# Score operands laid out through a scratch in HBM, with the two heads of a pair in the two row halves of the array

## The diff under test

The features of `tok` are turned once (4 transposes of `xp`, whose columns GpSimd has put in another order), and Q and K are projected straight into the turned form. ScalarE writes the high part, VectorE the low part, and SyncE stores both to a scratch in HBM and reads them back into `QS` and `KS` in the layout that the scores want, with 16 reads of 128 KB per stage and sequence. Heads b and b + 8 form a pair: one sits in partitions 0 to 63, the other in 64 to 127, and each matmul of the scores contracts over 64 rows. The ring takes a pair at a time in banks 0 and 1, the turned scores a pair at a time in banks 2 and 3, and each next pair waits until both banks are read. The causal masks are added once per head and bank, over both blocks. `turn_parts`, the repeats, the head mask and the copies out of PSUM are gone. The slots of the ring and of the turned scores are spread anew over the same 54 slots.

```diff
-RING = [("S", 0), ("S", 1), ("S", 2), ("S", 3), ("S", 4), ("S", 5), ("M", 0), ("S", 6), ("S", 7), ("S", 8), ("S", 9),
-        ("M", 1), ("S", 10), ("S", 11), ("S", 12), ("S", 13), ("M", 2), ("S", 14), ("S", 15), ("M", 3)]
-RING_SLOT = [*range(19), 20]
-TURNED_SLOT = [7, 8, 9, 10, 12, 13, 14, 15, 17, 18, 19, 20, 21, 22, 23, 24]
+RING = [("S", 0), ("S", 1), ("S", 2), ("M", 0), ("S", 3), ("S", 4), ("M", 1), ("S", 5), ("S", 6), ("M", 2), ("S", 7),
+        ("M", 3)]
+RING_SLOT = [0, 2, 4, 6, 7, 9, 11, 12, 14, 16, 17, 20]
+TURNED_SLOT = [8, 10, 13, 15, 18, 20, 23, 25]
...
-ATT_TURN_SLOT = [22, 23, 24, 25, 26, 27, 28, 29]
-TOK_TURN_SLOT = [36, 38, 39, 44, 46, 48, 49, 51]
...
+    OPERANDS = ("x", "q", "k")
+    Q_SIDE = {"tok": "x", "att": "q"}
+    K_SIDE = {"tok": "x", "att": "k"}
+    split_dram = {o: nc.dram_tensor(f"split_{o}", [2, 2, HD, NB, S], F32).ap() for o in OPERANDS}
...
-        xq_parts = sb("xq_parts", [P, T, NB, 5, 2 * HD], F32R)
-        k_parts = sb("k_parts", [P, T, NB, 4, 2 * HD], F32R)
-        unsplit = sb("unsplit", [P, T, D])
+        xp = sb("xp", [P, T, D])
+        high = {o: sb(f"high_{o}", [P, C2, S], F32R) for o in OPERANDS}
+        low = {o: sb(f"low_{o}", [P, C2, S], F32R) for o in OPERANDS}
         QS = {s: sb(f"QS_{s}", [P, NB, S], F32R) for s in ("tok", "att")}
-        KS = {s: sb(f"KS_{s}", [P, NB, 2, S], F32R) for s in ("tok", "att")}
+        KS = {s: sb(f"KS_{s}", [P, NB, S], F32R) for s in ("tok", "att")}
         blockmax = sb("blockmax", [P, 3, H])
-        negmax = sb("negmax", [P, T, H])
+        negmax = sb("negmax", [P, T, G, 2, P // 2])
...
+            def part(o, i, lag):
+                for level, (tile, ready) in enumerate(((high[o], high_ready[o]), (low[o], low_ready[o]))):
+                    after_apart(sp, ready, count(i, lag, 1, 1))
+                    sp.dma_start(split_dram[o][level].rearrange("r d b q -> (d b) r q"), tile[:].bitcast(F32)
+                                 ).then_inc(parted[o], DMA)
+
+            def stack(s, i, lag):
+                for half in range(2):
+                    b0, b1 = half * NB // 2, (half + 1) * NB // 2
+                    for r in range(2):
+                        for level in range(2):
+                            rows = slice(r * 64 + level * 32, r * 64 + level * 32 + 32)
+                            src = split_dram[Q_SIDE[s]][level, r, :, b0:b1, :].rearrange("d (a b) q -> d a (b q)", a=1)
+                            sp.dma_start(QS[s][rows, b0:b1, :].rearrange("p b q -> p (b q)").bitcast(F32),
+                                         src.to_broadcast([HD, 2, (b1 - b0) * S])).then_inc(stacked[s][half], DMA)
+                    if half == 0 and s == "att":
+                        after_apart(sp, parted["k"], count(i, lag, PARTED, PARTED))
+                    for r in range(2):
+                        for level in range(2):
+                            rows = slice(r * 64 + level * 32, r * 64 + level * 32 + 32)
+                            src = split_dram[K_SIDE[s]][:, r, :, b0:b1, :].rearrange("l d b q -> d l (b q)")
+                            sp.dma_start(KS[s][rows, b0:b1, :].rearrange("p b q -> p (b q)").bitcast(F32), src
+                                         ).then_inc(stacked[s][half], DMA)
+
+            part("x", 0, 0)
+            sp.wait_ge(parted["x"], PARTED)
+            stack("tok", 0, 0)
...
+                if att:
+                    part("q", i, 1)
+                    part("k", i, 1)
+                    after_apart(sp, parted["q"], count(i, 1, PARTED, PARTED))
+                    if routed:
+                        after_apart(sp, scores, run_count("att", i - 1, NB, NB))
+                    stack("att", i, 1)
+                if tok:
+                    part("x", i + 1, 0)
+                    after_apart(sp, parted["x"], count(i, 0, PARTED, 2 * PARTED))
+                    after_apart(sp, scores, run_count("tok", i, NB, NB))
+                    stack("tok", i + 1, 0)
...
+            def order(i):
+                after_apart(pool, gathered, count(i, 0, T * DMA, T * DMA))
+                after_apart(pool, x_turned, count(i, 0, 1, 0))
+                pool.tensor_copy(xp[:].rearrange("p t (r d j) -> p (t r) d j", r=2, d=HD),
+                                 xg[:].rearrange("p t (r j d) -> p (t r) d j", r=2, d=HD)).then_inc(x_ordered, 1)
...
-            def stack(s, i, m, k):
-                after(act, turned[s], count(i, 0, 2 * G, m + 1))
-                b = 2 * (m // 2)
-                src = bank[k].rearrange("p (b q) -> p b q", b=2)
-                for r in range(2):
-                    ins = act.activation(KS[s][:, b:b + 2, r, :], src, ACT.Copy, scale=headmask[:, r:r + 1])
-                ins.then_inc(stacked[s][0], 1)
...
-            def repeat(parts, places, who):
-                flat = parts[:].rearrange("p t b l w -> p (t b) l w")
-                for src, dst in places:
-                    ins = act.activation(flat[:, :, dst, :], flat[:, :, src, :], ACT.Copy)
-                ins.then_inc(who, 1)
+            def split_x(i):
+                after(act, x_turned, count(i, 0, 1, 1))
+                after(act, parted["x"], count(i, 0, PARTED, 0))
+                leave(high["x"][:], 7).then_inc(high_ready["x"], 1)
+
+            def split(o, bias, k, i, who):
+                after(act, who, count(i, 1, 1, 1))
+                after(act, parted[o], count(i, 1, PARTED, 0))
+                for r in range(2):
+                    ins = act.activation(high[o][:, r, :], bank[k][:, r * S:(r + 1) * S], ACT.Identity,
+                                         bias=bias[:, r:r + 1])
+                ins.then_inc(high_ready[o], 1)
...
+                for r in range(2):
+                    h = 2 * index + r
+                    if s == "tok":
+                        src, dst = bank[r].rearrange("p (t k) -> p t k", t=T), blockmax[:, 0:T, h]
+                    else:
+                        src, dst = bank[r][:, P:].rearrange("p (b k) -> p b k", b=3), blockmax[:, :, h]
+                    dve.tensor_reduce(dst, src, AX_X, ALU.max).then_inc(maxed, 1)
...
-            def stack(s, i, m, k):
-                after(dve, turned[s], count(i, 0, 2 * G, m + 1))
-                dve.tensor_copy(QS[s][:, m - 1:m + 1, :], bank[k].rearrange("p (b q) -> p b q", b=2)
-                                ).then_inc(stacked[s][1], 1)
+            def split_x(i):
+                after(dve, high_ready["x"], count(i, 0, 1, 1))
+                after(dve, parted["x"], count(i, 0, PARTED, 0))
+                dve.tensor_tensor(low["x"][:], bank[7].rearrange("p (c q) -> p c q", c=C2),
+                                  high["x"][:].bitcast(F32), ALU.subtract).then_inc(low_ready["x"], 1)
+
+            def split(o, bias, k, i):
+                after(dve, high_ready[o], count(i, 1, 1, 1))
+                after(dve, parted[o], count(i, 1, PARTED, 0))
+                for r in range(2):
+                    ins = dve.scalar_tensor_tensor(out=low[o][:, r, :], in0=bank[k][:, r * S:(r + 1) * S],
+                                                   scalar=bias[:, r:r + 1], in1=high[o][:, r, :].bitcast(F32),
+                                                   op0=ALU.add, op1=ALU.subtract)
+                ins.then_inc(low_ready[o], 1)
...
+            def project_turned(k, w, srcT, who):
+                for r in range(2):
+                    for c in range(C2):
+                        ins = pe.matmul(bank[k][:, r * S:(r + 1) * S], w[:, c, r * P:(r + 1) * P], srcT[:, c, :],
+                                        start=(c == 0), stop=(c == C2 - 1))
+                ins.then_inc(who, 1)
...
-            def turn_parts(s, i, m, k, left):
-                if left:
-                    turn_left(pe, s, i, 0, left - 1)
-                parts = xq_parts if s == "tok" or m % 2 else k_parts
-                for b in range(2):
-                    block_of = 2 * (m // 2) + b
-                    for t in range(T):
-                        first_place = 1 if parts is xq_parts and m % 2 == 0 else 0
-                        src = parts[:, t, block_of, first_place:first_place + 4, :].rearrange("p l w -> p (l w)")
-                        ins = pe.transpose(bank[k][:, b * S + t * P:b * S + (t + 1) * P].bitcast(F32R), src, identr[:])
-                ins.then_inc(turned[s], 1)
...
                 if n in RING_SLOT:
                     place = RING_SLOT.index(n)
                     kind, index = RING[place]
-                    tile = bank[place % 2]
-                    before_kind, before_index = RING[place - 2]
-                    if before_kind == "S":
-                        after(pe, maxed, run_count(s, i, H, before_index + 1 - (H if place < 2 else 0)))
-                    else:
-                        after(pe, negT_ready, run_count(s, i, G, before_index + 1 - (G if place < 2 else 0)))
+                    pairs_before = sum(k == "S" for k, _ in RING[:place])
```

(124 more changed lines are left out.)

181 lines of the change are left out of this document (71 added, 110 removed).

## The computation

```python
h = tok_ref(x)                       # B=16 sequences, S=256, D=256, 16 heads of 16
    x = emb[V]
    scores = einsum('bqhd,bkhd->bhqk', qh, qh) / sqrt(hd)      # no projections, no mask
    attn = softmax(scores); ctx = attn @ qh; x1 = LN(x + ctx @ w_o)
    LN(x1 + relu(x1 @ w1 + b1) @ w2 + b2)
h = h + attn_ref(layernorm(h))       # Q, K, V projections, causal softmax, summed over heads, @ WO
h = h + ffn_ref(layernorm(h))        # top-1 routing to 8 experts, capacity N/8
```

## The kernel as it stood

| | |
|---|---|
| Time, median of 3 runs | 1698.87 us (1696.86 to 1701.6) |
| Span of the profiled execution | 1696.6 us |
| Its own time busy: TensorE / its weight loads / VectorE / ScalarE / GpSimd | 86% / 67% / 50% / 44% / 22% |
| Chain that ended last | TensorE 54%, issue 13%, GpSimd 11%, VectorE 10%, DMA 4%, ScalarE 4% |
| L1141 (once per turn of the loop, two instructions) | x32, starts from 189.8 to 1408.2 us, so one turn takes 81.2 us |
| L1016, the transposes of `turn_parts` | 64 per steady turn, mean 0.257 us, overlapping |
| L997, one projection (8 instructions) | 1.9 us |
| L756, row maximum of one head, mean | 0.622 us |
| L575, exponential of one head, mean | 0.543 us |
| L1037 after waits, 1027.08 to 1030 us | the same `tok` score pair shows 0.80 us where it shows 0.50 us elsewhere |

### Its profile

One profiled execution on the slowest core, in us unless ns is written; L12 is line 12 of the kernel. 1 busy time (PEld: TensorE's weight loads), 2 busy tenths in 40 slices (PEclk: granted clock), 3 DMA queues, 4 the chain that ended last, 5 costly groups with the idle time before them and its releaser, 6 DMA issues.

```text
span 1696.6 us, 33064 instructions
## 1 busy us (share of the span) xinstructions
PE 1458.6 (86%) x10193; PEld 1136.4 (67%) x10193; DVE 855.8 (50%) x2276; ACT 742.9 (44%) x1484; POOL 369.7 (22%) x1184
## 2 busy tenths in 40 slices
PE   1779898989998989898989898989898683999898
PEld 1567676777676767676867676767677562566565
DVE  1445565655556565656565656665656352122121
ACT  1436363636364645455554545454546241211211
POOL 2121121313131312222222222213122211011011
PEclk9989999999999999999999999999999876999999
DMA  8000000000000000000000000000000202222420
GB/s 210 8 7 4 11 8 13 11 8 11 6 7 6 8 6 8 6 7 6 8 6 8 6 7 6 8 6 14 0 14 0 60 1 81 71 80 67 143 72 1
DMA packets 39952, 42.83 MB, mean 25 GB/s; under 512 B 13781, under 2 KB 34769, under 8 KB 39920
## 3 DMA queue, kind: packets, MB, share of 16 engines
q1 hardware_dynamic: 34176, 30.69, 6.2%
q0 software_dynamic: 5744, 11.73, 2.7%
HBM read 30.95 MB, written 16.91 MB: 28 GB/s over the span
## 4 chain that ended last, share of the span: by engine, by line
PE 54%; issue 13%; POOL 11%; DVE 10%; DMA 4%; ACT 4%; POOLq 2%; SPq 2%; ACTq 0%; DVEq 0%
PE bank L1208 7%; PE bank L997 7%; PE bank L1252 7%; PE bank L1110 7%; PE bank L1065 4%; PE bank L1080 4%; PE bank L1037 3%; PE bank L1016 3%; DMA scaled<-in_L_ffn_b_dram 3%; PE bank L1055 2%; DVE stats L732 2%; POOL corr L471 2%; POOL corr L473 2%; PE bank L990 2%; POOL corr L472 2%
## 5 line engine op out<-in xcount | busy, mean ns | idle before, releaser
L756 DVE TENSOR_REDUCE blockmax<-bank 128x2 f32<-128x512 f32 (+1 forms) x512 | 313.6, 622 | 221.6 <-PE bank L1037 117.4
L575 ACT ACTIVATE prob<-bank 128x512 f32<-128x512 f32 (+1 forms) x512 | 274.3, 543 | 298.3 <-PE bank L1065 146.8
L1037 PE MATMUL bank<-KS_tok,QS_tok 128*128 128x256 f32 x512 | 128.0, 339 | 56.2 <-DVE blockmax L756 55.1
L1037 PE MATMUL bank<-KS_att,QS_att 128*128 128x128 f32 (+1 forms) x512 | 145.5, 346 | 5.5 <-DVE blockmax L756 5.5
L1037 PEld LDWEIGHTS bank<-KS_tok,QS_tok 128*128 128x128 f32 x512 | 83.3, 201 | 90.0 <-DVE blockmax L756 70.8
L689 ACT ACTIVATE hid<-bank,mb_sb 128x512 f32<-128x512 f32 x64 | 44.0, 687 | 206.0 <-PE bank L1240 206.0
L1016 PE MATMUL bank<-identr,xq_parts 128*128 128x128 f32 x800 | 105.4, 257 | 31.8 <-ACT xq_parts L614 21.9
L1208 PE MATMUL bank<-feats,w_sb 128*128 128x256 f32 x512 | 127.1, 392 | 1.1 <-ACT feats L672 1.1
L567 ACT ACTIVATE negmaxT<-bank 4x256 fp32r<-4x256 f32 (+1 forms) x128 | 53.2, 415 | 169.1 <-PE bank L1045 169.1
L1110 PE MATMUL bank<-w_sb,hid 128*128 128x256 f32 x512 | 121.3, 380 | 1.0 <-issue 1.0
L1058 PE MATMUL bank<-negmaxT,identr 128*128 128x512 f32 x256 | 119.1, 465 | 2.8 <-ACT negmaxT L567 0.9
(11 more groups left out here) (198 smaller groups left out, 2739.1 us busy)
## 6 DMA issues: line engine op xcount, KB each, us to landing
w_sb<-in_L_ffn_W_dram SPq DMA_DIRECT2D x8, 1024.0 KB, 6.9
expert_slots<-h1b POOLq DMA_DIRECT2D x1, 4160.0 KB, 19.3
xe<-expert_slots SPq DMA_DIRECT2D x8, 520.0 KB, 3.8
out_dram<-h2row SPq DMA_DIRECT2D x16, 256.0 KB, 2.1
feats<-in_L_ffn_W_dram SPq DMA_DIRECT2D x4, 1024.0 KB, 5.9
mw<-in_L_ffn_W_dram SPq DMA_DIRECT2D x4, 1024.0 KB, 8.7
w_sb<-in_L_tok_w_dram SPq DMA_DIRECT2D x2, 1024.0 KB, 12.4
scaled<-in_L_ffn_b_dram SPq DMA_DIRECT2D x8, 128.0 KB, 7.5
```

Source lines behind the costliest of these rows:

```text
L575: act.activation(prob[:, g % 2, r, a:], bank[2 + h % 2][:, a:], ACT.Exp, scale=SCALE).then_inc(probs, 1)
L756: dve.tensor_reduce(dst, src, AX_X, ALU.max).then_inc(maxed, 1)
L1037: ins = pe.matmul(tile[:, col:col + keys], QS[s][:, h // 2, t * P:(t + 1) * P], KS[s][:, h // 2, h % 2, 0:keys], start=True, stop=not causal)
```

## Timing with the edit

The edit cost 8.2% of the run time.

The changed kernel takes 1835.89 us (median; 1832.79 to 1841.62) against 1698.09 us before, a ratio of 1.082 (95% interval 1.079 to 1.085). It is 138 us slower; 1640 was forecast.

The account below looks back on a forecast made before the run. TensorE was taken to carry most of the chain of waits, with little slack behind it; net 4 us per turn, 64 us over 16 turns, less a few at the start, gave 1640 us, range 1555 to 1725.

Parts of the forecast that it names:

- The sum was taken at the upper clock: Whole turn: net gain 4 us per turn, 64 us over 16 turns; lower clock named only in the slower case.
- its way to the other side: Whole turn: late small reads, pairs waiting for both banks, lower clock; turn 3 us longer, 1745 us; chance of slower 0.25.
- Ahead of the h1 turn TensorE only waits longer.: Before the turn of the normalised h1: normalisations keep their length, so TensorE's saved work becomes waiting.
- 3.5 us gained behind the x1 turn: After the turn of the normalised x1, where work is dense: 3.5 us gained per turn.
- 2.5 us gained between the first att score and the `w_o` projection: Between the first att score and the ctx and w_o steps: 2.5 us gained per turn.
- The route from the h1 turn to the first att score, 14 us instead of 12.2: Copy, projections 3.9, splits 1.5, store 2.1, reads 3 to 5 us: some 14 us, 2 us lost.
- A pair of heads 1.1 us instead of 2.1: Att scores on TensorE: row halves run at the same time, saving 8 us over eight pairs.
- Most of TensorE's saving doesn't reach the end.: Whole turn: about 16 us of TensorE's 81.2 us go, but little reaches the end; net 4 us.
- A few us more at the start for the first store and read.: Start of the kernel: the first store and read take a few us off the 64 us gain.
- Pairs that wait for both banks: Score pairs, part of the slower case: pairs wait for both banks; that case's turn grows by 3 us, chance 0.25.

Follow-up runs that it names:

- the one-head kernel with fixed operands: The kernel before, with operands laid out once at the start and the part transposes and their copies left out of the loop: 1636.68 us, ratio 0.963.

## Review

### Why the prediction was wrong

The main cause of the 138 us: with less work on TensorE between the same waits, the chip granted it the lower clock for a good part of each turn. The granted clock fell from 0.98 to 0.81 over the stretch from 300 to 1300 us of the two kernels. Three rows of that stretch: the kernel before, the changed kernel, and the changed kernel with useless matmuls put into its waits. The columns are window, length, busy time of TensorE, weight loads, VectorE, ScalarE and GpSimd, clock, DMA share, GB/s:

```profile
300.00:1300.00 1000.00, 909.70 (x7098) 731.27 (x7090) 606.60 (x1630) 523.95 (x1071) 249.00 (x854) 0.98 0.03 7
300.00:1300.00 1000.00, 809.23 (x5447) 556.60 (x5449) 465.27 (x1457) 347.15 (x777) 239.59 (x795) 0.81 0.23 70
300.00:1300.00 1000.00, 898.58 (x6562) 590.78 (x6560) 513.08 (x1591) 375.85 (x847) 260.16 (x866) 0.98 0.26 77
```

What shows that the clock is a cause and no mere symptom is the third kernel: with useless matmuls in its waits (some 11 us of work per turn) it took 1737.5 instead of 1835.9 us: a turn of the loop went from 89.0 to 81.9 us, and the clock in the loop from 0.81 to 0.98. The part of the same filling for which the kernel before has a wait (36 of the 52 matmuls) made that kernel 0.4% slower. The second cause is the way through HBM: with the att operands laid out once at the start, and their stores and reads left out of the loop, the changed kernel took 1776.9 us, 4.1 us less per turn. With all operands laid out once and the waits filled it took 1681.2 us and 79.0 us per turn, 1% less than before. A third part lies ahead of the steady turns: of the 138.7 us by which the profiled span grew, 21.8 us come before the first mark of the loop.

The Trainium skill, page "TensorE: Matmul & The Clock Gate", section "Part 1: The HAM clock gate", says that "the default state is throttled, and activity releases the throttle". By that rule the filling should raise the clock, and in both kernels it did (0.81 to 0.98, and 0.98 to 1.00). The same page of the Trainium skill tells, in the section "A second HAM failure mode: psum-queue depth-cycling", of a kernel in which TensorE idles shortly between groups of matmuls and its clock goes up and down. The traces agree: ahead of the turn of the normalised h1, where no wait of the changed kernel is longer than 1.31 us, the clock was 0.65 on average, and 1.00 once the same waits were filled.

Step by step:

- **The sum was taken at the upper clock.** The prediction added up a turn 4 us shorter (77.2 us) with nothing in the sum for the clock; it named the lower clock only in its way to the other side, as a part of 3 us per turn. Filling the waits gave back 7.1 us per turn. This is the step that failed most. The other steps failed too: with the clock back the turn took 81.9 us, 4.7 more than the sum. The evidence was at hand: the kernel before already had a clock of 0.81 in the one stretch where TensorE was busy for 14.4 of 18.3 us, and the change was going to thin out the others.
- **"Ahead of the h1 turn TensorE only waits longer."** Right for that stretch (18.3 us before, 19.2 after, 19.1 with the waits filled, which is what "at the upper clock" means below), wrong in what it leads to. Its slow clock reaches over the turn of h1: the Q projection behind it took 2.72 us instead of 1.99.
- **3.5 us gained behind the x1 turn.** Measured: 2.8 us lost, 29.6 us against 26.8. At the upper clock it was 26.0, so the gain of thinner work was 0.9 us, and the lower clock cost 3.6, of which 1.9 in the first eight matmuls of the feed-forward alone (3.78 us where later ones take 1.89).
- **2.5 us gained between the first att score and the `w_o` projection.** Measured: 0.3 us lost (12.2 us against 11.9), at a clock of 0.84. At the upper clock it was 10.6, a gain of 1.2.
- **The route from the h1 turn to the first att score, 14 us instead of 12.2.** The direction was right and the size too small: 16.8 us, and 15.2 at the upper clock. The priced terms of the 14 us add up to 10.5 to 12.5; the copy had no price of its own. The store was as forecast (2.1 us). The reads were not: SyncE's queue took 0.62 us to issue each 128 KB read, and the reads of K stood behind those of Q. The issues of SyncE in the changed kernel (start, length):

```profile
1142.78 0.36 SPq L375 DMA_DIRECT2D split_k<-low_k  x1
1143.62 2.48 SPq L385 DMA_DIRECT2D QS_att<-split_q  x4
1146.22 2.45 SPq L393 DMA_DIRECT2D KS_att<-split_k  x4
1148.71 2.50 SPq L385 DMA_DIRECT2D QS_att<-split_q  x4
```

From the issue of the last store at 1142.78 to the first score at 1151.06 pass 8.3 us, of which 4.9 are the issuing of eight reads; a read lands 2.9 us after its issue (median). From the first read's issue at 1143.62 to the score pass 7.4 us, where the prediction had 3 to 5. It took that from the bytes; by these rows most of it is the number of the reads. That fewer or larger reads would be quicker was not tried.

- **A pair of heads 1.1 us instead of 2.1.** The turned part of an att pair takes 0.78 us against 1.2 for two heads, the ring part (the scores for the row maximum) of a pair 0.66 (1159.65 to 1160.31) against about 0.84. So a pair took 1.44 us, and the eight pairs save 5.3 us where 8 were forecast. The halves run side by side only in part: the two broadcasts of 512 columns of a tok pair take 0.23 us from start to start, as long as one did before; but the four turned score matmuls of 256 columns of a tok pair take 0.33 (1141.38 to 1141.71), where the two of one head took 0.23 before (1038.75 to 1038.98), both with a projection behind them; two heads one after another would be 0.46. The masks still fill all rows (0.23 us in each part of an att pair), and a pair still has as many weight loads for its scores as two heads had. The Trainium skill, page "TensorE: Matmul & The Clock Gate", section "Part 3: Packing small matmuls — row/col tiling", has matmuls in distinct row groups run at the same time. The 512-column rows agree (0.23 us for both halves); the 256-column ones agree in part (0.33 us for both, 0.23 for one head).
- **Most of TensorE's saving doesn't reach the end.** Right. The kernel before without any of the 64 transposes per turn, and without the copies behind them, won 3.3 of 5.8 us per turn (1636.7 us). With the route and the clock out of the way the pairs in row halves are no faster than that: 79.0 us per turn against 77.9.
- **A few us more at the start for the first store and read.** The first score came 8.3 us later (50.70 us instead of 42.45). The first sequence then took 41.4 us from its first score to its `w_o` projection, where it took 30.3 before, a term that the prediction didn't have. In this turn no other work fills TensorE's waits, and two heads started every 2.18 us instead of every 1.58.

Pairs that wait for both banks are not the main cause in the loop: with the clock restored and the route gone, their kernel is 1.1 us per turn behind the one-head kernel with fixed operands. Ahead of the first mark it is 27.6 us behind, and there the first sequence took 42.6 us from its first score to `w_o`. That stretch was not filled. Its rows have the lengths of the lower clock (sixteen matmuls with `prob` take 1.93 us, and 1.07 later), although the record of the granted clock says 1.00 for it. So how much of it is the pairs' wait and how much the clock was not taken apart; nor was the 1.1 us. It also stays open whether a matmul on 64 rows counts for less towards the clock than one on 128, or whether it is only the shorter work; one would have to fill with both kinds and no run did.

### What to carry to other kernels

When an engine's work is cut and its waits stay, look at the granted clock by stretch before taking the saving: a stretch of the old kernel that is already thin and already slow, as here at 0.81, is a warning for those that the change will thin out. A cheap test is to put useless matmuls into the waits; if the kernel gets faster, the clock is what it lacks, and the cut work was partly what kept it up. A layout made by small transfers through HBM is priced by the issues on its queue and by who stands ahead in it too, and not by its bytes alone: here 4.9 of 8.3 us were issues.

### What the runs showed of the hardware

- Adding 11 us of matmuls to each turn of 89 us shortened it to 81.9 us, while the granted clock in the loop rose from 0.81 to 0.98.
- SyncE's queue took 0.62 us for the issue of a 128 KB read in rows of 4 KB into 32 partitions, and 0.36 us for a 256 KB store in rows of 1 KB from 128 partitions.
- The traffic of the tok route (36 GB/s in the loop, against 7 GB/s without it) did not show in the time: the changed kernel with the att operands laid out once and the one with all operands laid out once took 1776.9 us each.
- Two matmuls of 512 columns, one in each half of the rows, took 0.23 us from start to start of the next group, as one on all rows did; four of 256 columns took 0.33, against 0.23 for two on all rows.
